# Score stacks filled in groups of four heads, on partitions 16 apart

## What was changed

The dimensions of a head are spread 16 partitions apart in the stack, and the six terms lie beside each other at each of these places; even and odd groups use the lower and upper 8 of the 16 partitions, where the maxima's two rows lie as well. For that the partitions of q and k are ordered group first; the columns of the weights are reordered on the chip by four VectorE copies, and the biases and the rotation are loaded in four pieces. A transfer moves one term of one group (32 KB where it was 128 KB), 48 of them for each batch row where there were 12, all issued by SyncE; three of the first row were issued by GpSimd before. The scores of a unit wait for the 12 transfers of its own group. The contraction is over 128 partitions where it was 96 or 98.

```diff
+def row_offset(g):
+    return DH * (g % 2)
+def stack_rows(g, t):
+    return slice(row_offset(g) + t, P, DROW)
...
-        def stack_part(queue, n, row, part, done):
-            if part == 0:
+        def stack_part(queue, n, row, part, g):
+            if part == 0 and g == 0:
                 queue.wait_ge(q_set if n == "q" else k_set, row + 1)
-            queue.wait_ge((hi_ready, mid_ready, lo_ready)[part][n], row + 1)
+            if g == 0:
+                queue.wait_ge((hi_ready, mid_ready, lo_ready)[part][n], row + 1)
             for t, term_part in enumerate(TERMS[n]):
                 if term_part == part:
-                    queue.dma_start(stack[n][row][DH * t:DH * (t + 1), :, :], parts[n][:, part, :]
-                                    ).then_inc(done, 16)
+                    queue.dma_start(stack[n][row][stack_rows(g, t), HG * g:HG * g + HG, :],
+                                    parts[n][32 * g:32 * g + 32, part, :]).then_inc(stacked[row][g], 16)
...
-            sp.dma_start(rotation_s[:], rotation).then_inc(rotation_loaded, 16)
+            for g in range(NG):
+                sp.dma_start(rotation_s[32 * g:32 * g + 32, :, :].rearrange("p c t -> p (c t)"),
+                             by_unit(rotation.rearrange("p c t -> p (c t)"))[g]).then_inc(rotation_loaded, 16)
...
-            stack_part(sp, "q", 0, 0, stacked["q"][0])
-            for part in range(3):
-                stack_part(sp, "k", 0, part, stacked["k"][0])
+            for g in range(NG):
+                for name, part in FIRST_STACKS:
+                    stack_part(sp, name, 0, part, g)
...
-                for name in "qk":
-                    for part, at in enumerate((HI_AT[name], MID_AT[name], ROPE_AT[name][4])):
-                        if n == at:
-                            stack_part(sp, name, 1, part, stacked[name][1])
+                for (name, part, g), at in STACK_AT.items():
+                    if n == at:
+                        stack_part(sp, name, 1, part, g)
...
             def scores(i, u):
-                if u == 0 and g == 0:
-                    pe.wait_ge(stacked["k"][row], 16 * 6)
-                    pe.wait_ge(stacked["q"][row], 16 * (6 if row else 3))
+                if u == 0:
+                    pe.wait_ge(stacked[row][g], STACKED)
...
             def part_hi(name, row):
                 if row:
-                    act.wait_ge(stacked[name][0], 16 * (3 if name == "q" else 6))
+                    for g in range(NG):
+                        act.wait_ge(stacked[0][g], STACKED)
...
-            dve.wait_ge(qk_loaded, 32)
-            dve.wait_ge(rotation_loaded, 16)
+            dve.wait_ge(qk_loaded, 16)
+            for i, name in enumerate("qk"):
+                order = qk_s[:, WQK * i:WQK * (i + 1)].rearrange("p (d g h) -> p g d h", g=NG, h=HG)
+                for j in range(2):
+                    V_.tensor_copy(weight[name][:, j, :].rearrange("p (g d h) -> p g d h", g=NG, h=HG),
+                                   order[:, :, HALF * j:HALF * j + DH, :]).then_inc(weight_set[name], 1)
+            dve.wait_ge(bias_loaded, 16 * NG)
+            dve.wait_ge(rotation_loaded, 16 * NG)
...
-            for part in (1, 2):
-                stack_part(pool, "q", 0, part, q_stacked_pool)
...
-WARM = 9
+FIRST_STACKS = (("q", 0), ("q", 1), ("k", 0), ("q", 2), ("k", 1), ("k", 2))
+STACK_AT = {(name, part, g): first + (g if part == 2 else 2 * g if part == 1 else 3 * g // 2)
+            for (name, part), first in {("q", 0): 14, ("q", 1): 21, ("q", 2): 25, ("k", 0): 27, ("k", 1): 33, ("k", 2): 38
+                                        }.items() for g in range(NG)}
+WARM = 13
```

More of the change, by code:

```diff
@@ L40 @@
 TERMS = {"q": (0, 0, 0, 1, 1, 2), "k": (0, 1, 2, 0, 1, 0)}
-KS = 96
-MAXROW = 96
-KST = MAXROW + 2
+DROW = P // DH
+NTERM = len(TERMS["q"])
+STACKED = 16 * 2 * NTERM
 SU = 11
@@ L176, in transformer_layer @@
         qk_s = sb("qk_s", [P, 2 * WQK + 4])
-        weight = {"q": qk_s[:, 0:WQK], "k": qk_s[:, WQK:2 * WQK]}
-        bias = {n: [qk_s[:, 2 * WQK + 2 * i + j:2 * WQK + 2 * i + j + 1] for j in range(2)] for i, n in enumerate("qk")}
+        weight = {n: sb(n + "_weight", [P, 2, P]) for n in "qk"}
+        bias_s = sb("bias_s", [P, 4])
+        bias = {n: [bias_s[:, 2 * i + j:2 * i + j + 1] for j in range(2)] for i, n in enumerate("qk")}
         rotation_s = sb("rotation_s", [P, 2, T])
@@ L234, in transformer_layer @@
         PV, XA, MO = bank("PV"), bank("XA"), bank("MO")
+        xT0_loaded = sem("xT0_loaded")
+        weight_set = {n: sem("weight_set_" + n) for n in "qk"}
         qk_loaded, rotation_loaded, x_loaded = sem("qk_loaded"), sem("rotation_loaded"), sem("x_loaded")
@@ L248, in transformer_layer @@
         lo_ready = {n: sem("lo_ready_" + n) for n in "qk"}
-        stacked = {n: [sem(f"stacked_{n}{r}") for r in range(ROWS)] for n in "qk"}
-        q_stacked_pool = sem("q_stacked_pool")
+        stacked = [[sem(f"stacked{r}_{g}") for g in range(NG)] for r in range(ROWS)]
+        bias_loaded = sem("bias_loaded")
         v_ready, v_copied = sem("v_ready"), sem("v_copied")
@@ L274, in transformer_layer, with by_unit @@
         block = ctx.enter_context(nc.Block())
-        def stack_part(queue, n, row, part, done):
-            if part == 0:
+        def stack_part(queue, n, row, part, g):
+            if part == 0 and g == 0:
                 queue.wait_ge(q_set if n == "q" else k_set, row + 1)
-            queue.wait_ge((hi_ready, mid_ready, lo_ready)[part][n], row + 1)
+            if g == 0:
+                queue.wait_ge((hi_ready, mid_ready, lo_ready)[part][n], row + 1)
             for t, term_part in enumerate(TERMS[n]):
                 if term_part == part:
-                    queue.dma_start(stack[n][row][DH * t:DH * (t + 1), :, :], parts[n][:, part, :]
-                                    ).then_inc(done, 16)
+                    queue.dma_start(stack[n][row][stack_rows(g, t), HG * g:HG * g + HG, :],
+                                    parts[n][32 * g:32 * g + 32, part, :]).then_inc(stacked[row][g], 16)
+        def by_unit(dram):
+            return dram.rearrange("(d g h) c -> g d h c", g=NG, h=HG)
         @block.sync
@@ L288, in _ @@
             sp.dma_start(qk_s[:], qk_consts).then_inc(qk_loaded, 16)
-            sp.dma_start(xT_s[0][:], xT[:, 0:T]).then_inc(qk_loaded, 16)
-            sp.dma_start(rotation_s[:], rotation).then_inc(rotation_loaded, 16)
+            sp.dma_start(xT_s[0][:], xT[:, 0:T]).then_inc(xT0_loaded, 16)
+            for g in range(NG):
+                sp.dma_start(rotation_s[32 * g:32 * g + 32, :, :].rearrange("p c t -> p (c t)"),
+                             by_unit(rotation.rearrange("p c t -> p (c t)"))[g]).then_inc(rotation_loaded, 16)
             sp.dma_start(consts_s[:], consts).then_inc(const_loaded, 16)
@@ L311, in _ @@
                         h0 = HG * (i % NG)
-                        sp.dma_start(qs[i // NG][MAXROW:MAXROW + 2, h0:h0 + HG, :], nrows[i % 2][:]
+                        top_row = row_offset(i % NG) + NTERM
+                        sp.dma_start(qs[i // NG][top_row:top_row + 2, h0:h0 + HG, :], nrows[i % 2][:]
                                      ).then_inc(nrow_stacked[i % 2], 16)
-                for name in "qk":
-                    for part, at in enumerate((HI_AT[name], MID_AT[name], ROPE_AT[name][4])):
-                        if n == at:
-                            stack_part(sp, name, 1, part, stacked[name][1])
+                for (name, part, g), at in STACK_AT.items():
+                    if n == at:
+                        stack_part(sp, name, 1, part, g)
                 for r in range(ROWS):
@@ L329, in project @@
             def project(name, row, j, dst):
-                nc.tensor.matmul(dst[:], weight[name][:, P // 2 * j:P // 2 * j + P], xT_s[row][:],
+                nc.tensor.matmul(dst[:], weight[name][:, j, :], xT_s[row][:],
                                  start=True, stop=True).then_inc(proj_ready[name], 1)
@@ L342, in scores @@
                 row, g = divmod(i, NG)
-                if u == 0 and g == 0:
-                    pe.wait_ge(stacked["k"][row], 16 * 6)
-                    pe.wait_ge(stacked["q"][row], 16 * (6 if row else 3))
-                    if row == 0:
-                        pe.wait_ge(q_stacked_pool, 16 * 3)
+                if u == 0:
+                    pe.wait_ge(stacked[row][g], STACKED)
+                    if i == 0:
                         pe.wait_ge(masks_loaded, 16)
@@ L357, in scores @@
                     h, at = HG * g + hg, n * j
-                    nc.tensor.matmul(dst[:, at:at + n], qs[row][0:KS, h, P * qt:P * (qt + 1)], ks[row][0:KS, h, 0:n],
+                    nc.tensor.matmul(dst[:, at:at + n], qs[row][:, h, P * qt:P * (qt + 1)], ks[row][:, h, 0:n],
                                      start=True, stop=False)
@@ L388, in key_scores @@
                     h, n = HG * g + hg, T - P * kb
```

(30 more changed lines are left out.)

## What the kernel has to compute

```python
q, k = rope(split_heads(x @ Wq.T + bq)), rope(split_heads(x @ Wk.T + bk))
v = split_heads(x @ Wv.T + bv)
att = softmax(where(causal, q @ k.T / sqrt(8), -inf))
x = layernorm(x + merge_heads(att @ v) @ Wo.T + bo)
gates = softmax(x @ Wg);  top 2, divided by their sum
x = layernorm(x + sum_e gate_e * (x @ We[e] + be[e]))
```

## The kernel as it stood

| what | value |
|---|---|
| median of 3 runs | 173.58 us (170.56 to 176.8) |
| profiled execution, span of the slowest core | 170.2 us |
| PE / DVE / ACT / POOL busy | 127.9 / 101.0 / 69.2 / 68.8 us |
| PE idle before the first scores, on the k stack | 19.7 us |
| PE idle before key scores, on the maxima | 6.0 us in 2 waits |
| granted TensorE clock, 0 to 20 us / 20 to 41 / 41 to 53 / 53 to 60 | 1.00 / 0.59 / 0.64 / 0.65 |
| granted clock, 60 to 75 us / 75 to 100 / 100 to 150 | 0.77 / 0.93 / 1.00 |
| share of the chain that ended last: DMA | 24% |

### Its profile

One profiled execution on the slowest core, in us unless ns is written; L12 is line 12 of the kernel. 1 busy time (PEld: TensorE's weight loads), 2 busy tenths in 40 slices (PEclk: granted clock), 3 DMA queues, 4 the chain that ended last, 5 costly groups with the idle time before them and its releaser, 6 DMA issues.

```text
span 170.2 us, 2459 instructions; the slowest of 8 cores (164.1 to 170.2 us)
## 1 busy us (share of the span) xinstructions
PE 127.9 (75%) x865; PEld 68.1 (40%) x865; DVE 101.0 (59%) x267; ACT 69.2 (41%) x152; POOL 68.8 (40%) x85
## 2 busy tenths in 40 slices
PE   7699900003969972994999999998999998989900
PEld 2254500001425531451555454564636454648600
DVE  5376300001998760484577988779891436589883
ACT  3014500000012851472566766666478582610720
POOL 8408999600022580244032222215124055272572
PEclk9999975555585696599699999999999999999996
DMA  4823877597005255552000000000000000100102
GB/s 77 217 82 59 99 74 86 57 127 154 38 6 71 32 71 57 64 55 30 0 4 4 1 1 4 2 0 6 0 0 2 6 0 0 31 0 0 35 2 62
DMA packets 6964, 6.87 MB, mean 40 GB/s; under 512 B 840, under 2 KB 6216, under 8 KB 6952
## 3 DMA queue, kind: packets, MB, share of 16 engines
q1 hardware_dynamic: 6712, 6.32, 24.7%
q0 software_dynamic: 240, 0.39, 2.0%
HBM read 2.97 MB, written 0.52 MB: 21 GB/s over the span
## 4 chain that ended last, share of the span: by engine, by line
PE 43%; DMA 24%; DVE 14%; ACT 6%; issue 4%; POOL 4%; SPq 2%; POOLq 0%; ACTq 0%; DVEq 0%
DMA ks<-k_parts 13%; PE S L358 11%; PE ST L389 9%; PE PV L405 8%; DMA qs<-nrows 8%; PE S L360 5%; DMA xT_s<-xT 3%; DVE nmax L683 3%; SPq L283 2%; PE S L497 2%; ACT prob L564 2%; DVE st L710 2%; ACT scaled L617 2%; DVE x L794 1%; PE XA L331 1%
## 5 line engine op out<-in xcount | busy, mean ns | idle before, releaser
L683 DVE TENSOR_REDUCE nmax<-S 128x1 f32<-128x512 f32 (+3 forms) x88 | 52.6, 637 | 42.1 <-PE S L360 42.0
L564 ACT ACTIVATE prob<-ST 128x512 f32<-128x512 f32 x80 | 45.5, 601 | 37.6 <-PE ST L389 37.4
L358 PE MATMUL S<-ks,qs 96*128 96x512 bf16 (+3 forms) x128 | 40.0, 352 | 21.4 <-DMA ks<-k_parts 19.7
L899 POOL TENSOR_SCALAR_AFFINE_SELECT prob<-prob 128x512 f32<-128x512 f32 x32 | 20.3, 636 | 52.9 <-ACT prob L564 52.9
L389 PE MATMUL ST<-qs,ks 98*128 98x512 bf16 (+3 forms) x128 | 33.0, 321 | 6.7 <-DMA qs<-nrows 6.0
L358 PEld LDWEIGHTS S<-ks,qs 96*128 96x128 bf16 x128 | 14.1, 111 | 40.6 <-DMA ks<-k_parts 19.9
L360 PE MATMUL S<-masks_s 128*128 128x128 bf16 x128 | 29.1, 251 | 0.0
L405 PE MATMUL PV<-prob,vx 128*32 128x512 f32 (+3 forms) x256 | 24.6, 459 | 0.9 <-POOL prob L899 0.8
L389 PEld LDWEIGHTS ST<-qs,ks 98*128 98x128 bf16 x128 | 11.2, 104 | 17.1 <-DMA qs<-nrows 6.6
L360 PEld LDWEIGHTS S<-masks_s 128*128 128x128 bf16 x128 | 14.5, 113 | 4.2 <-issue 2.3
L571 ACT COPY nrows<-XA 32x128 bf16<-32x128 bf16 x8 | 1.9, 242 | 29.6 <-PE XA L373 29.6
(11 more groups left out here) (137 smaller groups left out, 166.8 us busy)
## 6 DMA issues: line engine op xcount, KB each, us to landing
ks<-k_parts SPq DMA_DIRECT2D x12, 128.0 KB
qs<-q_parts SPq DMA_DIRECT2D x9, 128.0 KB
xT_s<-xT SPq DMA_DIRECT2D x2, 256.0 KB, 6.2
rotation_s<-rotation SPq DMA_DIRECT2D x1, 512.0 KB, 6.7
x_s<-x SPq DMA_DIRECT2D x2, 256.0 KB, 15.4
we_s<-we SPq DMA_DIRECT2D x1, 512.0 KB, 8.4
out<-x SPq DMA_DIRECT2D x4, 128.0 KB, 1.8
qs<-q_parts POOLq DMA_DIRECT2D x3, 128.0 KB, 12.6
```

Source lines behind the costliest of these rows:

```text
L358: nc.tensor.matmul(dst[:, at:at + n], qs[row][0:KS, h, P * qt:P * (qt + 1)], ks[row][0:KS, h, 0:n], start=True, stop=False)
L564: nc.scalar.activation(prob[:, TU * (v % 2) + t, :], ST[t % 2][:], ACT.Exp, scale=SCALE).then_inc(exp_done, 1)
L683: V_.tensor_reduce(nmax[i % 2][:, heads[0]:heads[-1] + 1, qt], S[k % 3][:, 0:n * len(heads)].rearrange("p (h n) -> p h n", n=n), AX.X, ALU ...
L899: G_.affine_select(out=block_, in_=block_, compare_op=ALU.is_ge, fill=0.0, base=0, pattern=pattern, channel_multiplier=-1).then_inc(masked, 1)
```

## Measured

The kernel now needs 5.5% more time.

| | before | changed | ratio |
|---|---|---|---|
| first measurement, median (range) | 173.58 us (169.34 to 180.67) | 179.56 us (179.24 to 180.57) | 1.0552 (1.0478 to 1.0625) |
| repeated later beside other kernels | 178.22 us (177.38 to 179.12) | 180.51 us (179.09 to 181.43) | 1.0144 (1.0055 to 1.0233) |

The change made the kernel slower, by 6 us in the first measurement, to just outside the range of 168 to 179 us. In the repetition the difference was 2.3 us (1.4%), because the kernel before was slower there.

What follows compares the result with a forecast made beforehand. Bound by the first row's stacks, then the maxima's transfer: scores 17 us earlier not reaching the end, 2.7 us lost, 3.7 back, third transfer little changed, 0.5 added; in sum nothing to speak of: 174 us, range 168 to 179.

Steps and rivals of the forecast that it cites:

- about 0.5 us at the start: Opening of the kernel: the on-chip weight copies and the rotation in four pieces add about 0.5 us.
- an earlier first score wouldn't reach the end: First row: scores start 17 us earlier, but key scores still need the first maxima; in sum nothing to speak of.
- the first scores: First row: twelve issues from about 13 us end at 21, scores start near 24 us, 17 us earlier.
- The maxima of the first group: SyncE's queue, first row: their transfer goes out at 49.4 us, behind 48 issues and five loads; 49.24 before.
- the key scores: First row: maxima land near 55.5 us, behind 1.3 MB of x and expert loads, and key scores need them.
- the 2.7 that were forecast: First row: maxima land near 55.5 us rather than at 52.8, so 2.7 us are lost.
- The third transfer of maxima: Behind 22 issues (14.9 us) from 62.7: goes out at 77.6, not 74.63, and lands near 80.2 instead of 80.4.
- The wait of 3.7 us for the second transfer: Second transfer of maxima: 7.07 us behind 128 KB transfers; behind 32 KB ones 3.7 us would come back.
- An issue: SyncE: each transfer issue costs about 0.675 us, independent of size; 48 take 32.4 us from 13 to 45.4.
- the five loads: SyncE, after the first row's 48 issues: five issues of about 0.8 us each, from 45.4 to 49.4 us.
- the 2.5 us of landing: First row's stacks: 2.5 us to land after twelve issues end at 21 us, before first scores near 24.
- A transfer of maxima behind small stack transfers: Later maxima: 2.6 us may do behind 32 KB transfers, where the second took 7.07 and the third 5.79.

## Afterwards

### Why the prediction was wrong

The prediction was 174 us in a range of 168 to 179; measured were 179.56.

**The main cause: the clock, by way of four more opening matmuls.** The change raises the number of warm-up matmuls at the start from 9 to 13. In many executions some of the cores are granted only 0.81 of the full 2.4 GHz from about 12 us to the end, whenever TensorE is busy; these cores are called fallen. On a fallen core an expert matmul took 437 ns and not 379, and in the changed kernel such a core ends at 177.2 us at the median where the others end at about 168. The kernel takes as long as its slowest core. By number of opening matmuls, the cores that fell were, in the kernel before, 0 of 32 with 5, 44 of 104 with 9 (20 of 56 and 24 of 48) and 32 of 32 with 13; in the changed kernel 4 of 40 with 9 and 62 of 80 with 13 (26 of 40 and 36 of 40). With 9 matmuls and all else of the change the median was 170.56 us, and 169.46 to 170.56 in the three of five executions without a fallen core; with 13 it was 179.56 and 180.51, and every execution had fallen cores. So it is that number that takes the changed kernel from some 170 us to 180.

**How much slower it is depends on the kernel before.** In the first measurement that kernel took 169.34 to 180.67 us, and the difference was 6 us. In two later measurements each of its 13 executions had at least two fallen cores and took 177.1 to 179.67 us, and the changed kernel was 2.3 us slower than the later of the two medians. The new stacks and loads by themselves have a smaller share: about 1 us on cores that had not fallen (168.3 and 167.7 us at the median against 166.8 and 166.9), and 2 us on fallen ones (177.2 us against 175.2, with 13 opening matmuls in both).

**The step that failed: a term was missing.** The sum held issues, landings and loads, and "about 0.5 us at the start"; the line that set 13 warm-up matmuls in place of 9 was in the diff and was given no price, and the granted clock was taken to stay as the profile before showed it. In the runs that line cost some 9 us in the slowest core. The profile before was of an execution without one fallen core (0.868 to 0.886), while the three times beside it went from 170.56 to 176.8 us, a spread that the prediction did not ask about.

**How it comes about, as far as it was shown.** In the profiles the granted clock falls between 11 and 13 us, among the projections. The number of opening matmuls also changes how the cores enter these. With 5 every core of the profiled execution began its projections at half speed (2.08 us for the first pair of matmuls, twice the 1.02 of later pairs, which fits the 1.2 GHz level, though the granted clock reads 1.00 there), with 13 every core at full speed (at most 1.26 us), with 9 some of each (one slow core of eight in the kernel before, three in the changed one). Entering at full speed is not enough for a fall: with 13 all eight cores of the changed kernel's first profile did so and four fell, and in the profile of the kernel before seven did so and none fell. Nor does the number seem to be all: with 9 in both and side by side, 4 of 40 cores fell in the changed kernel and 20 of 56 in the kernel before, which made the changed kernel 8.8 us faster at the median. In the changed kernel with 9 TensorE stood idle for at least 1.1 us on every core before the projections, mostly for the weights reordered by VectorE; in the kernel before it stood idle for at most 1.4 us, and on four cores for less than 0.2. No run separated the number, this gap and the speed at entry, so the mechanism between the number and the fall stays open. The readings fit a limit on what the cores draw together, but the current was not measured. The Trainium skill, page "TensorE: Matmul & The Clock Gate", Part 1, describes a peak-current limiter that takes a whole die to 13/16 of the clock, 1.95 GHz, once three of its cores run dense matmuls. 13/16 is 0.8125, and the traces agree with their 0.81 in kernels that keep all eight cores busy. They don't agree on its reach: the fallen cores came in pairs, once only cores 2 and 3, another time 0, 1, 4 and 5, and not as whole dies.

**Rivals that fell.** That contracting over 128 partitions in place of 96 costs the clock: with 96 partitions 30 of 32 cores had still fallen, and with 128 and 9 warm-ups 4 of 40. Core 4 of the changed kernel was at 0.81 nine microseconds before its first scores. That the idle stretch of TensorE between 36 and 53 us brings it down: with the maxima issued by ScalarE TensorE was busy for 11.45 of these 17 us and 28 of 32 cores fell, in its profile all by 13 us. That the first measurement was a bad spell: on one chip in the same minutes 36 of 40 cores fell in the changed kernel and 24 of 48 in the kernel before, and with 5 warm-ups none of 32.

**The steps that held.** That an earlier first score wouldn't reach the end was right. On a core that had not fallen the first scores were to start near 24 us and started at 21.9. The maxima of the first group were to go out at 49.4, behind 48 issues and five loads of the same engine, and went out at 45.83; the key scores were to start at 55.5 and started at 53.61, against 52.56 on the same core before (52.77, which the prediction took, is where the chain enters that matmul). On three other cores they started 1.5 to 3.0 us later than before, around the 2.7 that were forecast. The third transfer of maxima was to go out at 77.6 and went out at 75.98. The wait of 3.7 us for the second transfer was to go, and is gone; the third unit's key scores start at 77.94 us, against 80.47 before.

**Sizes that were off.** An issue takes 0.63 us and not 0.675, which is 2 of the 3.6 us by which the first maxima went out earlier; the five loads were issued in 2.5 us and not in 4, which is 1.5 more. For the 2.5 us of landing after the last of twelve issues no row was given; measured were 1.4. A transfer of maxima behind small stack transfers takes 1.91 us, not 2.6. The on-chip weight copies and the rotation in four pieces were put at 0.5 us; on cores that had not fallen the whole change cost about 1 us at the median. Part of that is in the opening: the first rotation starts at 8.71 us and not at 7.06 on core 2, and at 9.98 and not at 8.91 on core 0, after waiting for the rotation that is loaded in four pieces.

**Where the 19 us went.** The first scores came 19 us earlier and the end no earlier. With the maxima issued by ScalarE the first key scores start at 35.27 us, so it was SyncE's queue that held them. But only 3.5 to 4 us of the end come back, because TensorE then waits for other transfers that SyncE issues late: 9.4 us in one wait for the second row's stacks, 48 further issues until 78 us, and 4.7 us for a mask on GpSimd, which stood behind the load of the output bias. The Trainium skill, page "DMA: Bandwidth & Descriptors", section "Issuing engines are not separate DMA queues", says that issuing from several engines saves only the time of issuing. The runs agree: that time was the limit of the first row, and it was saved for 8 of more than 100 transfers.

### What to carry to other kernels

Warm-up matmuls aren't free insurance when all cores run at once: count, over several executions and core by core, how many have a lowered clock, and try fewer of them as well as more; in the kernel before 5 in place of 9 gave a ratio of 0.9584. A constant that is raised along with a larger change is a change of its own and wants a run of its own: with 9 left as it was, this change gave 170.56 us beside 179.32, though two of its five executions had fallen cores and took over 180. Where the time is that of the slowest of 8 cores, a small share of slowed cores per execution already sets the median, so a median can't tell 20 cores of 56 (179.32 us) from 32 of 32 (179.04 us). And when a transfer is cut into four so that its first part comes early, add up the issues of the engine that also sends the next thing on the path: 48 at 0.63 us are 30 us.

### What the hardware showed that was not expected

- A third value of the granted clock beside 0.50 and 1.00: 0.81, from about 12 us on, and again after each idle stretch in which it was at 0.50. Fallen cores ended 7 to 11 us after the others of the same kernel at the median, which ended at 164 to 176 us.
- It comes to cores in pairs (0 and 1, 2 and 3, 4 and 5, 6 and 7): in none of the executions whose cores were recorded did one of a pair fall without the other.
- It is decided early and by little: with 9 opening matmuls of 0.4 us the count of fallen cores went from 2 to 6 in executions of the same kernel on the same chip.
- At the very start the granted clock of the profile reads 1.00 while pairs of matmuls take 2.08 us that later take 1.02: the durations have to be looked at as well.
- With the dimensions 12 partitions apart the stack transfers were issued 0.71 us apart, with 16 it was 0.63, for the same bytes.
